# A large matrix product on eight cores: 32 full tiles, or seven half-sized block products for each pair of tiles

## What was changed

Tiles `p` and `p + 16` of the second product are made together. Their weights are four blocks, A11 and A12 (tile `p`, first and second half of the inputs) and A21 and A22 (tile `p + 16`), each 128 x 2048; the activations `X1` are four blocks B11, B12, B21, B22 of 2048 inputs x 512 tokens. VectorE makes S1 = A21 + A22, S2 = S1 - A11, S3 = A11 - A21 (in the place of A21) and S4 = A12 - S2 (in the place of A12) for every pair, and once T1 = B12 - B11, T2 = B22 - T1, T3 = B22 - B12, T4 = B21 - T2, all in bf16. TensorE then makes, in this order,

- P1 = A11 B11 (copied out by ScalarE as the start of C11), and P2 = A12 B21 in other banks
- U2 = P1 + S2 T2, on top of P1 in its banks (copied out as the start of C12)
- P5 = S1 T1 (copied out)
- U3 = U2 + S3 T3, in the same banks (copied out as the start of C22)
- P5 + S4 B22, on top of P5
- U3 + A22 T4, on top of U3, which is C21

and VectorE adds C11 = P1 + P2, C22 = U3 + P5 and C12 = U2 + (P5 + S4 B22) in f32, applies the norm, bias and residual to each quarter of 512 tokens, and each quarter is stored by itself. Products with a ones column take two matmuls of 258 columns, some of the others two of 256, P5 and its successor one of 512. The weights of the `B` term come with the weight tile (`w2_in` has 128 more columns) and no longer in a load of their own. `T1` to `T4` take the memory of `X`. The first product is as before, but for the columns of ones of `X1`, which stand on both sides now.

Core of the diff, with most removed lines left out (they are in the listing above):

```diff
+HT = NT // 2
+TH = T // 2
+DB = D + 128
+XC = T + 4
+EC = TH // 2 + 2
...
+        ps = e(nc.psum_tensor("pbanks", [128, 4096], F32))
+        def bank(i):
+            return ps[:, 512 * i:512 * (i + 1)]
+        pS, pM = bank(6), bank(7)
...
+        def x1_half(k0, h):
+            return X1[:, k0:k0 + HT, 2 + TH * h:2 + TH * (h + 1)]
+        T1 = xflat[:, 0:8192].rearrange("p (k t) -> p k t", k=HT)
+        T3 = xflat[:, 8192:16384].rearrange("p (k t) -> p k t", k=HT)
+        T4 = xflat[:, 16384:24576].rearrange("p (k t) -> p k t", k=HT)
+        T2 = xflat[:, 24576:24576 + HT * (TH + 2)].rearrange("p (k t) -> p k t", k=HT)
+        S1, S2 = mflat[:, 0:2048], mflat[:, 2048:4096]
+        la = mflat[:, 4096:4096 + 2 * TC].bitcast(F32)
+        hw, hwd = mflat[:, 6400:6400 + T], mflat[:, 7424:7424 + TH]
+        cexp = sq[:, 1, :]
+        c11 = fb[:, 0:2 * EC]
+        c12 = fb[:, 2 * EC:4 * EC]
+        c22 = fb[:, 4 * EC:4 * EC + TH]
+        p5 = fb[:, 4 * EC + TH:4 * EC + 2 * TH]
+        c21 = fb[:, 2 * TC + 512:2 * TC + 512 + TH]
...
+        def duo(lo, hi):
+            return ps[:].rearrange("p (b c) -> p b c", c=512)[:, lo:hi + 1:hi - lo, 0:EC]
+        def acc_a(p):
+            return (4, 5) if p % 2 == 0 else (0, 1)
+        acc_b = (2, 3)
+        def acc_c(p):
+            return 6 + p % 2
+        def halves(ap):
+            return ap.rearrange("p (b c) -> p b c", b=2)
+        def data(ap):
+            return halves(ap)[:, :, 2:EC]
...
+            for p in range(HT):
+                y.wait_ge(sY, 4 * p + 1)
+                y.dma_start(yt_out[p][:, 0:TH].rearrange("p (b c) -> p b c", b=2), data(c11)).then_inc(sSt[0], 16)
+                y.wait_ge(sY, 4 * p + 2)
+                y.dma_start(yt_out[p + HT][:, TH:T], c22).then_inc(sSt[1], 16)
+                y.wait_ge(sY, 4 * p + 3)
+                y.dma_start(yt_out[p][:, TH:T].rearrange("p (b c) -> p b c", b=2), data(c12)).then_inc(sSt[2], 16)
+                y.wait_ge(sY, 4 * p + 4)
+                y.dma_start(yt_out[p + HT][:, 0:TH], c21).then_inc(sSt[3], 16)
+            for q in range(4):
+                y.wait_ge(sSt[q], 16 * HT)
...
+            for j in range(NT):
+                i = NT + 1 + j
                 if i - NWB < NT:
                     g.wait_ge(sP, i - NWB + 1)
                 elif i - NWB == NT:
                     g.wait_ge(sA, 1)
+                elif j % 2 == 0:
+                    g.wait_ge(sP3, j // 2 - 1)
                 else:
...
+                    g.wait_ge(sP4, j // 2 - 1)
+                g.dma_start(W[:, i % NWB, :], w2_in[j // 2 + HT * (j % 2)], max_dma_last_dim=8448).then_inc(sW[i % NWB], 16)
...
+            a.wait_ge(sA, 1)
+            a.activation(as3(la), pieces3(0), AF.Copy).then_inc(sAc, 1)
+            def copy_p1(p):
+                a.wait_ge(sP1, p + 1)
+                if p >= 1:
+                    a.wait_ge(sSt[0], 16 * p)
+                    a.wait_ge(sY, 4 * p - 1)
+                a.activation(halves(c11), duo(*acc_a(p)), AF.Copy).then_inc(sP1c, 1)
+            def copy_u2(p):
+                a.wait_ge(sU2, p + 1)
+                if p >= 1:
+                    a.wait_ge(sSt[2], 16 * p)
+                    a.wait_ge(sAf, p)
+                a.activation(halves(c12), duo(*acc_a(p)), AF.Copy).then_inc(sU2c, 1)
+            def copy_p5(p):
+                a.wait_ge(sP5, p + 1)
+                if p >= 1:
+                    a.wait_ge(s5f, p)
+                a.activation(p5, bank(acc_c(p)), AF.Copy).then_inc(sP5c, 1)
+            def copy_u3(p):
+                a.wait_ge(sU3, p + 1)
+                if p >= 1:
+                    a.wait_ge(sSt[1], 16 * p)
+                a.activation(halves(c22), duo(*acc_a(p))[:, :, 2:EC], AF.Copy).then_inc(sU3c, 1)
+            copy_p1(0)
+            copy_factors(1)
+            copy_u2(0)
             a.wait_ge(sDf, 1)
             a.activation(rt[:, 5, :], rt[:, 4, :], AF.Exp).then_inc(sEx, 1)
...
+            copy_p5(0)
+            copy_u3(0)
+            for p in range(1, HT):
+                copy_p1(p)
+                copy_u2(p)
+                copy_p5(p)
+                copy_u3(p)
...
+            def weight_sums(p):
+                i, j = NT + 1 + 2 * p, NT + 2 + 2 * p
+                a11 = W[:, i % NWB, 0:2048]
+                a21, a22 = W[:, j % NWB, 0:2048], W[:, j % NWB, 2048:4096]
+                v.wait_ge(sW[i % NWB], w_landed(i))
+                v.wait_ge(sW[j % NWB], w_landed(j))
+                if p >= 1:
+                    v.wait_ge(sP5, p)
+                    v.wait_ge(sU2, p)
+                own(v.tensor_tensor(S1, a21, a22, op=ALU.add))
+                v.tensor_tensor(S2, S1, a11, op=ALU.subtract).then_inc(sWs, 1)
+                v.tensor_tensor(a21, a11, a21, op=ALU.subtract).then_inc(sWs, 1)
+            def weight_sum4(p):
+                a12 = W[:, (NT + 1 + 2 * p) % NWB, 2048:4096]
+                v.wait_ge(sP2, p + 1)
+                v.wait_ge(sWs, 2 * p + 1)
+                v.tensor_tensor(a12, a12, S2, op=ALU.subtract).then_inc(sW4, 1)
             for n in range(3, NT + 1):
...
+                if n == NT:
+                    weight_sums(0)
+                evict1_psum(n - 1)
+                evict1_sum(n - 1)
                 if n + 1 < NT:
                     mask_weights(n + 1)
                 if n + 2 < NT:
                     reduce_mask(n + 2)
+            v.wait_ge(sX1, NT)
+            v.memset(T2[:, :, 0:2], 1.0)
+            own(v.tensor_tensor(T1, x1_half(0, 1), x1_half(0, 0), op=ALU.subtract))
+            v.tensor_tensor(T2[:, 0:8, 2:2 + TH], x1_half(HT, 1)[:, 0:8], T1[:, 0:8], op=ALU.subtract)
             variance(1)
+            v.tensor_tensor(T2[:, 8:HT, 2:2 + TH], x1_half(HT, 1)[:, 8:HT], T1[:, 8:HT],
+                            op=ALU.subtract).then_inc(sT2, 1)
             factors(1)
+            v.tensor_tensor(T3[:, 0:8], x1_half(HT, 1)[:, 0:8], x1_half(0, 1)[:, 0:8], op=ALU.subtract)
+            factor_rows(1)
+            v.tensor_tensor(T3[:, 8:HT], x1_half(HT, 1)[:, 8:HT], x1_half(0, 1)[:, 8:HT],
+                            op=ALU.subtract).then_inc(sT3, 1)
+            weight_sum4(0)
...
-            factor_rows(1)
+            v.wait_ge(sT2, 1)
+            v.tensor_tensor(T4, x1_half(HT, 0), T2[:, :, 2:2 + TH], op=ALU.subtract).then_inc(sT4, 1)
...
+            v.wait_ge(sAc, 1)
             v.wait_ge(sCa, 8)
...
+            own(v.scalar_tensor_tensor(la[:, 0:T], nbc[:, 0:T], la[:, 1024:1025], la[:, 0:T],
+                                       op0=ALU.mult, op1=ALU.add))
+            own(v.tensor_tensor(la[:, 0:T], la[:, 0:T], rbc[:, 0:T], op=ALU.mult))
             v.wait_ge(sCm, 1)
...
+            v.tensor_tensor(hw[:, 0:TH], la[:, 0:TH], bank(0), op=ALU.mult)
+            own(v.tensor_tensor(hw[:, TH:T], la[:, TH:T], bank(1), op=ALU.mult))
+            v.tensor_tensor(hwd, hw[:, 0:TH], hw[:, TH:T], op=ALU.subtract).then_inc(sHw, 1)
+            weight_sums(1)
+            def finish(ap, n, h, cs, shape):
+                cols = slice(TH * h, TH * (h + 1))
+                own(v.tensor_tensor(ap, ap, shape(rbc[:, cols]), op=ALU.mult))
+                v.scalar_tensor_tensor(ap, ap, bias[:, n:n + 1], shape(X1[:, n, 2 + TH * h:2 + TH * (h + 1)]),
+                                       op0=ALU.add, op1=ALU.add).then_inc(sY, 1)
+            def flat(ap):
+                return ap
+            for p in range(HT):
+                cs1, cs2 = c11[:, 0:1], c12[:, 0:1]
+                if p == 0:
+                    v.wait_ge(sL22, 1)
                 else:
...
+                    v.wait_ge(sP2, p + 1)
+                v.wait_ge(sP1c, p + 1)
+                v.tensor_tensor(halves(c11), halves(c11), duo(*acc_b), op=ALU.add).then_inc(sBf, 1)
+                if p >= 1:
+                    weight_sum4(p)
+                v.wait_ge(sBf, p + 1)
+                own(v.scalar_tensor_tensor(data(c11), halves(nbc[:, 0:TH]), cs1, data(c11), op0=ALU.mult, op1=ALU.add))
+                finish(data(c11), p, 0, cs1, halves)
+                if 1 <= p < HT - 1:
+                    weight_sums(p + 1)
+                v.wait_ge(sU3c, p + 1)
+                v.wait_ge(sP5c, p + 1)
+                v.tensor_tensor(c22, c22, p5, op=ALU.add).then_inc(s5f, 1)
+                v.wait_ge(s5f, p + 1)
+                if p == 0:
+                    v.tensor_tensor(c22, c22, bank(7), op=ALU.add).then_inc(sLf, 1)
+                    v.wait_ge(sLf, 1)
+                own(v.scalar_tensor_tensor(c22, nbc[:, TH:T], cs2, c22, op0=ALU.mult, op1=ALU.add))
+                finish(c22, p + HT, 1, cs2, flat)
+                v.wait_ge(sP3, p + 1)
+                v.tensor_tensor(data(c12), data(c12), halves(bank(acc_c(p))), op=ALU.add).then_inc(sCf, 1)
+                v.wait_ge(sCf, p + 1)
+                own(v.scalar_tensor_tensor(data(c12), halves(nbc[:, TH:T]), cs1, data(c12), op0=ALU.mult, op1=ALU.add))
+                finish(data(c12), p, 1, cs1, halves)
```

(175 more changed lines are left out.)

118 lines of the change are left out of this document (12 added, 106 removed).

## The computation

```python
x = L0_attn_data.reshape(8192, 4096)
# first layer: masked square product
w = weight * block_mask                       # 32 x 32 blocks, [4096, 4096]
x1 = x + layernorm(x) @ w.T
# second layer: square product, bias, and a top-2 mixture of 8 low-rank experts
h = layernorm(x1)
probs = softmax(h @ W_router.T)
combine = top2_normalised(probs)              # [8192, 8]
hw = (h @ A.T) * combine                      # rank 16 for each expert: 128 columns
out = x1 + h @ W_base.T + b_base + 2.0 * hw @ B.T
```

## Where the time went without the edit

| what | value |
|---|---|
| measured time, median of three runs | 1022.76 us |
| span of the profiled execution, slowest core | 1020.3 us |
| TensorE matmuls, busy | 971.5 us (95%), 6265 matmuls |
| VectorE, busy | 498.6 us (49%) |
| ScalarE, busy | 74.8 us (7%) |
| granted TensorE clock, mean of the core | 0.993 |
| moved by the core's DMA | 129.18 MB, mean 127 GB/s |

### Profiler output for the unedited kernel

The page is one execution under the profiler, slowest core; times in us unless marked ns, Lnnn a source line. Parts: engine busy times, 40 slices in busy tenths (PEclk is TensorE's granted clock), DMA queues, the critical chain, the costliest instruction groups (busy, mean ns, idle before and its releaser), DMA issues.

```text
span 1020.3 us, 14688 instructions; the slowest of 8 cores (1017.6 to 1020.3 us)
## 1 busy us (share of the span) xinstructions
PE 971.5 (95%) x6265; PEld 587.4 (58%) x6265; DVE 498.6 (49%) x558; ACT 74.8 (7%) x79; POOL 84.6 (8%) x124
## 2 busy tenths in 40 slices
PE   0759999999999999999999999999999999999998
PEld 0226566666666666666666655555555555555555
DVE  3015767657655665566524343433344434433443
ACT  1642000000000000000002000000000000000000
POOL 7000111100110101100000000000000000000000
PEclk9889999999999999999999999999999999999999
DMA  9999999999998999999447366655665566556611
GB/s 136 168 158 166 173 169 168 171 173 168 148 149 141 150 142 144 147 152 141 80 70 125 56 131 125 99 106 105 124 105 101 107 122 109 99 105 122 114 52 42
DMA packets 36865, 129.18 MB, mean 127 GB/s; under 512 B 2496, under 2 KB 3136, under 8 KB 36800
## 3 DMA queue, kind: packets, MB, share of 16 engines
q0 software_dynamic: 31616, 111.16, 70.6%
q1 hardware_dynamic: 5184, 17.08, 4.3%
HBM read 222.60 MB, written 16.78 MB: 235 GB/s over the span
## 4 chain that ended last, share of the span: by engine, by line
PE 88%; DMA 6%; another core or an unknown queue 4%; DVE 1%; issue 0%; POOL 0%; DVEq 0%; POOLq 0%
PE pslot L480 65%; PE pslot L624 19%; DMA W<-w_in 6%; PE pslot L657 1%; PE pstat L498 1%; PE pslot L618 1%; PE pslot L632 1%; DVE W L297 0%; PE pslot L629 0%; PE pmisc L492 0%; POOL MK L173 0%; DVE MK L266 0%; PE pmisc L512 0%; DVE MK L267 0%
## 5 line engine op out<-in xcount | busy, mean ns | idle before, releaser
L480 PE MATMUL pslot<-X,W 128*128 128x342 bf16 x4800 | 720.6, 309 | 19.2 <-DMA X<-xt_in 17.5
L480 PEld LDWEIGHTS pslot<-X,W 128*128 128x128 bf16 x4800 | 464.7, 98 | 267.4 <-issue 31.8
L624 PE MATMUL pslot<-X,W 128*128 128x512 bf16 x896 | 199.0, 379 | 0.0
L624 PEld LDWEIGHTS pslot<-X,W 128*128 128x128 bf16 x896 | 87.7, 99 | 102.0
L449 DVE SCALAR_TENSOR_TENSOR tt__51<-nbc,pslot 128x1026 f32<-128x1026 f32 x17 | 21.9, 1287 | 166.6 <-PE pslot L618 166.6
L332 DVE SCALAR_TENSOR_TENSOR tt__51<-nbc,pslot 128x1026 f32<-128x1026 f32 x32 | 41.2, 1288 | 118.8 <-PE pslot L480 118.8
L297 DVE TENSOR_TENSOR W<-W,mb 128x4096 bf16<-128x4096 bf16 x30 | 68.7, 2292 | 8.3 <-DVE mb L294 4.8
L266 DVE TENSOR_TENSOR MK<-MK 128x2048 bf16<-128x2048 bf16 x32 | 39.0, 1220 | 56.8 <-DMA MK<-mk_in 56.8
L246 ACT ACTIVATE sq<-X 128x1024 bf16<-128x1024 bf16 x32 | 33.8, 1057 | 410.9 <-PE pstat L498 256.7
L212 POOL DMA_DIRECT2D W<-w_in x32 | 22.8, 714 | 444.2 <-PE pslot L618 209.4
L446 DVE SCALAR_TENSOR_TENSOR tt__51<-nbc,pslot 128x1024 f32<-128x1024 f32 x14 | 18.0, 1285 | 72.3 <-PE pslot L632 72.3
(11 more groups left out here) (108 smaller groups left out, 246.2 us busy)
## 6 DMA issues: line engine op xcount, KB each, us to landing
W<-w_in POOLq DMA_DIRECT2D x62, 1024.0 KB, 12.6
MK<-mk_in POOLq DMA_DIRECT2D x32, 1024.0 KB, 12.1
yt_out<-X SPq DMA_DIRECT2D x31, 512.0 KB, 8.6
X<-xt_in POOLq DMA_DIRECT2D x16, 512.0 KB, 38.0
W<-w_in POOLq DMA_DIRECT2D x8, 256.0 KB, 71.6
W<-a_in POOLq DMA_DIRECT2D x1, 1024.0 KB, 10.1
X<-b_in POOLq DMA_DIRECT2D x1, 1024.0 KB, 16.7
yt_out<-X SPq DMA_DIRECT2D x2, 171.0 KB, 2.4
```

Source lines behind the costliest of these rows:

```text
L480: ins = t.matmul(piece(slot, c), lhs(i, kt), src[:, kt, PC * c:PC * (c + 1)], start=start, stop=stop, skip_group_check=True)
L624: t.matmul(psl[slot][:, 512 * h:512 * (h + 1)], lhs(i, kt), X1[:, kt, 512 * h:512 * (h + 1)], start=(kt == 0), stop=False, skip_group_chec ...
```

## A guess before measuring

The prediction took TensorE, busy in all 440 us of the stretch, to set the time. Its terms summed as 1022.8 - 51 + 3 + 10 = 985 us, with 972 to 1001 us in 8 cases of 10.

## Measured

Run time went down by 3.6%.

| what | before | after |
|---|---|---|
| measured time, median | 1022.32 us | 985.25 us |
| ratio, 95% interval | | 0.9635 (0.9617 to 0.9653) |
| span of the profiled execution, slowest core | 1020.3 us | 983.6 us |
| spans of all cores | 1017.6 to 1020.3 us | 975.3 to 983.6 us |
| TensorE busy | 971.5 us, 6265 matmuls | 916.1 us, 6714 matmuls |

The kernel is 37 us faster. In the profiled executions the cores, which were within 3 us of each other, now lie up to 8 us apart.

A forecast was written before the change was run, and what follows sets the result against it.

The forecast's parts named there:

- columns and matmuls of 16 pairs: TensorE, second product: a pair of tiles takes 25.8 us instead of 29.0 us, a gain of 16 x 3.2 = 51 us.
- more handovers between phases: Second product: seven handovers per pair instead of two may cost 0.2 us more, 3 us in all.
- start of the second product: First two pairs: late activation sums delay the first pair's quarters; about 9 us idle TensorE, 1 us before it.
- The cost of a short matmul: TensorE, second product: about 5 ns per matmul beside its columns; short ones should not be held by weight loads.
- VectorE and ScalarE: Per pair: VectorE some 18 us of 25.8, staying off the path; ScalarE four copies of about 0.6 us.
- The slower side: Second product: short matmuls take 149 ns, a pair 32.4 us, kernel near 1090 us; slower by over 2%: chance 0.04.

## Review

### Why the prediction was right, and where it was not

**The main cause.** TensorE sets the time of the kernel before all through the second product, and the change makes it stream about seven eighths of the columns there (59,584 in place of 67,650 for a pair of output tiles). Such a pair took 29.0 us before and takes 25.47 us after where nothing disturbs it: 16 x 3.53 = 56.5 us less. Of this gain 37 us are left: the kernel loses about 19 us again, 16.6 us of them because output quarters are stored out of single buffers and the next copy into the buffer waits for the store. That the missing product is all the gain was shown from both sides: the kernel before with one eighth of its second product left out took 966.3 us, 56.2 us less; the changed kernel with one of its seven products made twice took 1037.3 us, 52 us more than the change and 15 us more than the kernel before, with 28.93 us for a pair.

**The sum, term by term.** The measured 985.25 us lie beside the forecast of 985.0 us, in the range of 972 to 1001 us; but this closeness has luck in it: the gain in the pairs was put 8.5 us too low (-48 us with the handovers, -56.5 us measured), and the losses 9 us too low (+10 us against +19.3 us).

| term | forecast | measured, slowest core |
|---|---|---|
| columns and matmuls of 16 pairs | -51 us | -56.5 us |
| more handovers between phases | +3 us | included above |
| start of the second product | +10 us | +0.5 + 12.8 idle + 1.9 at the lower clock = +15.2 us |
| short waits in later pairs | 0 | +4.1 us |
| sum | -38 us | -37.2 us |

The gaps of the fourth row are idle time of TensorE; by the length of its pairs core 3 lost 5.1 us there, so the sum closes to about 1 us.

**The cost of a short matmul.** The forecast put 5 ns on each matmul beside its columns, and had the short ones free of their weight loads. The second part held: matmuls of 258 columns follow each other at 0.111 us. The 5 ns were too many: a pair has 59,584 columns, 24.83 us at 2.4 GHz, and 199 matmuls (166 of 256 or 258 columns and 33 of 512; the forecast counted 168 short ones, which changes its sum by 0.01 us a pair), so (25.47 - 24.83) / 199 = 3.2 ns each, the seven handovers included. The Trainium skill, "TensorE: Matmul & The Clock Gate", section "Back-to-back issue gap", gives N / 2.4 + 2.5 ns as the isolated gap of a matmul of N columns at the upper clock; by that rule a pair would take an estimated 25.3 us, and the trace's 25.47 us agree with it. For a stream of weight loads and matmuls the same section gives about 131 ns at 512 columns, and with this the measurement does not agree: 16 such matmuls, each with new weights, took 3.45 us, 216 ns each.

**The start.** The mechanism was named in part. It was forecast that the first pair would be finished late, because its expert term waits for VectorE's activation sums and the router work among them, and that the second pair's first copy would have to wait, with 9 us of idle time on TensorE. The lateness was so. But the forecast had that copy wait for VectorE to finish three quarters of the first pair (which it did at 589.1 us), and it waited for the store of the first quarter out of the one buffer that the copy writes (595.8 us), with 12.8 us of idle time. The wait that was forecast would have cost 6.2 us: so much it was in the kernel whose two weight loads were held back until that store had landed. Stores were not in the sum at all, and 9 us came nearer to the 12.8 us than the mechanism behind them deserved. With second buffers for two of the four quarters (C11 and C12), and VectorE's work as it was, the time fell to 968.7 us: these two single buffers cost 16.6 us. With a second buffer for the first of them alone it was 981.0 us, since the next store then held the next copy.

**The clock behind the wait.** The forecast counted idle time at its length. TensorE's granted clock had fallen to 0.50 (1.2 GHz) in the 12.8 us of idling and stayed there until behind 600 us; 18 matmuls of 258 columns took 0.215 us each in place of 0.111 us, 1.9 us more.

**VectorE and ScalarE.** They were forecast to stay off the path, VectorE with 18 us of work in a pair; it is busy for 203.89 of 340 us on an undisturbed core, or 15.3 us of 25.47 us. ScalarE's copies took 0.60 us. Both held.

**The stores.** A store of one quarter, 256 KB, took 13.5 us when two weight tiles were loaded beside it, and at most 2.9 us when these were held back. Holding them back did not help the kernel (987.4 us), because they then met the store of another quarter (C12), which took 16.1 us. The same collision comes back in each pair, as a weight slot comes free just when a quarter is finished: in one pair of the slowest core the loads were issued at 718.0 and 721.7 us, the store of C12 at 721.4 us, and the copy that waits for it began at 735.0 us. On that core it costs the 4.1 us of the table. The Trainium skill, "DMA: Bandwidth & Descriptors", section "Queues, rings and completion order", says that each DMA engine goes round robin between the queues that have work for it, packet by packet. The direction agrees, a small store being drawn out by large loads on another queue; how the packets were mixed no run here shows.

**The slower side.** If short matmuls had cost what those of 342 columns do, 149 ns, the kernel would have ended near 1090 us. Nothing of this was seen.

### What to carry to other kernels

Where one engine is busy without a break, count its work in the new form, then list every buffer that the new form writes anew in each round, and ask when the store out of it lands, not when it was computed. A store that shares the DMA engines with large loads has to be given the time of the loads, here 12 to 16 us and not 3. When one wait is taken away, look at the next buffer in the row before counting the gain: one second buffer gave 4 to 5 us, two gave 16.6 us.

### What the runs showed of the hardware that was not expected

- Half of the cores were slower in stores and loads, and not always the same ones. In the profiled execution of the kernel after, between 600 and 950 us, the median store of 256 KB took 3.7 to 6.5 us on cores 1, 2, 5 and 6, and 8.0 to 11.6 us on cores 0, 3, 4 and 7, with weight loads at 11.5 to 12.0 us and 13.6 to 13.9 us. These four cores ended at 981 to 983.6 us, the others at 975.3 to 977.5 us. Which cores end later changes from one execution to the next, but it was one of each two neighbours (0 and 1, 2 and 3, 4 and 5, 6 and 7) in all four: cores 0, 3, 4 and 7 in this one, 0, 2, 5 and 6, 1, 2, 5 and 6, and 1, 2, 4 and 6 in the others, each 4.6 to 7.2 us behind its neighbour. So it is nothing fixed in a core. With second buffers for C11 and C12 all eight were within 2 us in the profiled execution and within 4 to 5 us in the others. Why one of two neighbours is held back was not tried.
- Matmuls of 128 x 128 weights by 256 or 258 columns, each with new weights, ran close to the rate of their columns: 0.111 us from one of 258 columns to the next and 0.109 us for 256, against 0.1075 and 0.107 us of streaming at 2.4 GHz.
